# State-space stage: softplus as one ScalarE function, and another order of the head and the boundary

## The edit

Softplus of a chunk becomes one ScalarE activation that reads PSUM and adds the bias; the table loads around it move. Delta times xc stays, for chunks 0 and 1 on VectorE before the steps, for 2 and 3 on GpSimd inside them. In the head three of the four gates move behind the first broadcast of B. At the boundary the projections of the first three chunks of sequence 1 go into the last two steps of sequence 0, and the skip operations of sequence 0 go behind the first product of sequence 1. The PSUM banks and semaphore counts follow. In attention two hardware loops are written out. The core of the diff:

```diff
-SOFTPLUS_AT = ((2, 4, 6, 8, 10, 11, 12, 13), (1, 2, 3, 4, 6, 7, 8, 9))
+LATE_INPUT_AT = (2, 4)
 MAMBA_OUT = ((1, 6), (2, 3))
-XP_BANKS, Z_BANKS, DELTA_BANKS = ((4, 5, 0, 2), (7, 1, 6, 7)), ((3, 4, 0, 6), (7,) * 4), ((6, 5, 3, 4), (0, 7, 4, 5))
-DT_BANK, BC_BANK = (6, 1), (2, 6)
+XP_BANKS, Z_BANKS, DELTA_BANKS = ((4, 5, 0, 2), (7, 1, 6, 7)), ((3, 4, 5, 6), (7,) * 4), ((0, 2, 3, 6), (0, 7, 1, 6))
+DT_BANK, BC_BANK = (6, 1), (5, 6)
+FIRST_GATES = 1 + 2 * (EC - 1)
...
+        def delta_input(eng, b, c):
+
+            return eng.tensor_tensor(dx[:, c * T:(c + 1) * T], delta_of[b][c], xc_of[b][c], ALU.mult)
...
+                def step_input(k, of=b):
+
+                    pe.wait_ge(s["xc"], of * EC + max(k + 1, 2 * of))
+                    return project(bank(DT_BANK[of]), WxdT, DTR, k, of)
+
+                def row_input(k, of=b):
+
+                    pe.wait_ge(s["xc"], of * EC + max(k + 1, 2 + of))
+                    return project(bank(BC_BANK[of]), WxbT, 96, k, of)
...
-                    self.mamba_input(0, 0)
-                    self.mamba_input(0, 1)
+                    for c in range(EC):
+                        self.mamba_input(0, c)
                     for n in range(LEAD - 2, LEAD):
                         self.side_piece(0, n)
-                    self.mamba_input(0, 2)
-                    self.mamba_input(0, 3)
                     step_input(0)
                     self.mamba_gate(0, 0)
                     step_input(1)
-                    self.mamba_gate(0, 1)
                     step_input(2)
                     step_input(3).then_inc(s["dt"], 1)
-                    row_input(0)
+                    for k in range(EC):
+                        last = row_input(k)
+                    last.then_inc(s["bc"], 1)
                     pe.wait_ge(s["dtT"], 1)
                     step_output(0)
                     step_output(1)
...
+                    pe.wait_ge(s["zs"], 1)
                     step_output(2)
                     step_output(3)
                 else:
-                    step_input(0)
-                    step_input(1)
-                    add_state(STEPS - 2, 0)
-                    step_input(2)
-                    for k in range(3):
-                        row_input(k)
                     step_input(3).then_inc(s["dt"], 1)
                     row_input(3).then_inc(s["bc"], 1)
                     pe.wait_ge(s["dtT"], 2)
                     pe.wait_ge(s["mul"], HEAD + 2 * STEPS)
-                    step_output(0)
-                    step_output(1)
-                    add_state(STEPS - 1, 0)
-                    pe.wait_ge(s["yr"], 4)
-                    step_output(2)
+                    for c in range(EC - 1):
+                        step_output(c)
+                    pe.wait_ge(s["left"], 3)
+                    pe.wait_ge(s["crows"], 2)
                     step_output(3)
+                    add_state(STEPS - 2, 0)
...
                 broadcast_b(0)
-                pe.wait_ge(s["abs"], (b + 1) * EC)
-                open_sums()
+                if b == 0:
+                    self.mamba_gate(0, 1)
+                    self.mamba_gate(0, 2)
+                    pe.wait_ge(s["delta"], EC)
+                    self.mamba_gate(0, 3)
+                    for n in range(LEAD, EARLY):
+                        self.side_piece(0, n)
+                else:
+                    add_state(STEPS - 1, 0)
+                    pe.wait_ge(s["delta"], 2 * EC)
                 for t in range(STEPS):
                     if t + 1 < STEPS:
                         broadcast_b(t + 1)
+                    if t == 1:
+                        if b:
+                            pe.wait_ge(s["yr"], 4)
+                        else:
+                            pe.wait_ge(s["zs"], 3)
+                        open_sums()
...
+                    if b == 0 and t == STEPS - 2:
+                        step_input(0, 1)
+                        step_input(1, 1)
+                    if b == 0 and t == STEPS - 1:
+                        step_input(2, 1)
+                        for k in range(EC - 1):
+                            row_input(k, 1)
...
-                    with pe.Fori(first, end) as g:
+                    for g in range(first, end):
...
-                    self.side_silu(0, 1)
                     self.mamba_input(0, 2)
                     self.mamba_silu(0, 0)
                     self.mamba_input(0, 3)
+                    self.side_silu(0, 1)
                     self.mamba_silu(0, 1)
                     gate(0)
                     self.mamba_silu(0, 2)
-                    gate(1)
                     self.mamba_silu(0, 3)
...
                     self.mamba_silu(1, 2)
                     self.mamba_silu(1, 3)
-                nc.scalar.preload_act_table_set("natural_log_exp_and_others")
                 act.wait_ge(s["dt"], b + 1)
                 nc.scalar.activation(dtT, bank(DT_BANK[b]), ACT.Copy).then_inc(s["dtT"], 1)
+                nc.scalar.preload_act_table(ACT.Softplus)
...
+                def softplus(c):
                     act.wait_ge(s["dl"], b * EC + c + 1)
...
+                    nc.scalar.activation(delta_of[b][c], bank(DELTA_BANKS[b][c]), ACT.Softplus,
+                                         bias=c_bdt[:, c:c + 1]).then_inc(s["delta"], 1)
 
                 def part(i, rows, src):
                     nc.scalar.activation(bc_stack[0:rows, :], src[0:rows, :], ACT.Copy).then_inc(s["part"], 1)
 
-                if b == 0:
-                    absolute(0)
-                    logarithm(0)
-                    absolute(1)
-                    logarithm(1)
                 act.wait_ge(s["bc"], b + 1)
                 part(0, 96, bank(BC_BANK[b]))
-                if b == 1:
-                    absolute(0)
-                    logarithm(0)
-                nc.scalar.activation(c_rows, bank(BC_BANK[b])[0:2 * DS, :], ACT.Copy).then_inc(s["crows"], 1)
-                if b == 1:
-                    absolute(1)
-                    logarithm(1)
+                softplus(0)
                 act.wait_ge(s["left"], 2 * b + 1)
                 part(1, 64, bc_rest)
-                if b == 0:
-                    absolute(2)
+                nc.scalar.activation(c_rows, bank(BC_BANK[b])[0:2 * DS, :], ACT.Copy).then_inc(s["crows"], 1)
+                softplus(1)
                 act.wait_ge(s["left"], 2 * b + 2)
                 part(2, 32, bc_rest)
-                if b == 1:
-                    absolute(2)
-                absolute(3)
-                if b == 0:
-                    raw_gate(2)
-                    raw_gate(3)
+                softplus(2)
+                softplus(3)
+                nc.scalar.preload_act_table_set("natural_log_exp_and_others")
                 act.wait_ge(a_ready, 2)
...
                         if base + t >= D_SLOTS:
                             act.wait_ge(s["scan"], HEAD + 2 * (base + t - D_SLOTS) + j + 1)
                         if n == 0:
-                            act.wait_ge(s[("dx", "dx_p")[half]], b * 2 + j + 1)
+                            act.wait_ge(s["delta"], b * EC + c + 1)
...
                     for i in range(2 * (1 - b), UNITS):
                         if step_of(b, up_end(i)) + 3 == t:
-                            if b == 1 and i == 0:
-                                act.wait_ge(s["sp"], 4 * 3 - 1)
-                            silu(i, {(0, 2): (2, 3), (1, 0): (0, 1), (1, 1): (2, 3)}.get((b, i), ()))
-                    if t in ((2, 8), (1, 5))[b]:
-                        logarithm(2 + t // 5)
-                        rounded(2 + t // 5)
+                            silu(i, {(0, 2): (1, 2, 3), (1, 0): (0, 1), (1, 1): (2, 3)}.get((b, i), ()))
+                    if b == 0 and t < 2:
+                        for c in ((1, 2), (3,))[t]:
+                            raw_gate(c)
...
+                def first_input(c):
+                    dve.wait_ge(s["delta"], b * EC + c + 1)
+                    delta_input(v, b, c).then_inc(s["dx"], 1)
+
+                if b == 1:
+                    dve.wait_ge(s["hc"], HEAD + STEPS - 1)
+                left(0, 64, bank(BC_BANK[b]))
+                first_input(0)
+                left(1, 32, bc_rest)
+                first_input(1)
+                dve.wait_ge(s["delta"], b * EC + 3)
...
                     times_b(t)
+                    if b == 1 and t == 0:
+                        add_skip(1, 0)
                     scan(t)
...
-                    with dve.Fori(half * HH // 2, (half + 1) * HH // 2) as g:
+                    for g in range(half * HH // 2, (half + 1) * HH // 2):
...
-                    if t in SOFTPLUS_AT[b]:
-                        softplus(*divmod(SOFTPLUS_AT[b].index(t), 4))
+                    if t in LATE_INPUT_AT:
+                        c = 2 + LATE_INPUT_AT.index(t)
+                        pool.wait_ge(s["delta"], b * EC + c + 1)
+                        delta_input(nc.gpsimd, b, c).then_inc(s["dx_p"], 1)
```

(75 more changed lines are left out.)

10 lines of the change are left out of this document (removed).

## What the kernel has to compute

```python
x = x + 0.5 * ffn(layernorm(x))
x = x + mamba(layernorm(x))
x = x + 0.5 * ffn(layernorm(x))
x = x + 0.5 * moe(layernorm(x))
x = x + attention(layernorm(x))
x = x + 0.5 * moe(layernorm(x))

def mamba(x):                      # 512 inner channels, 16 states, rank 128
    xp, z = split(x @ W_in.T)
    xc = silu(conv_b + causal_conv(xp, conv_w))      # 4 taps
    dt, Bm, Cm = split(xc @ W_x.T)
    delta = softplus(dt @ W_dt.T + b_dt)
    dA = exp(delta[..., None] * A)
    dBx = delta[..., None] * Bm[:, :, None, :] * xc[..., None]
    h_t = dA_t * h_(t-1) + dBx_t                     # over the tokens
    y = (einsum('bles,bls->ble', h, Cm) + xc * Dp) * silu(z)
    return y @ W_out.T
```

## Baseline

| | before |
|---|---|
| time, median of three | 843.04 us |
| profiled execution: span (its own time is not recorded apart from it) | 845.8 us |
| TensorE busy | 754.4 us, 89% |
| VectorE busy | 561.1 us, 66% |
| ScalarE busy | 407.3 us, 48% |
| GpSimd busy | 254.9 us, 30% |
| GpSimd multiplication by C, L2316 | 64 times, 2370 ns each |
| scan, L2005 | 128 times, 1204 ns each |
| multiplication by B, L1997 | 128 times, 682 ns each |
| decays, L1522 | 128 times, 712 ns each |

### Its profile

One profiled execution on the slowest core, in us unless ns is written; L12 is line 12 of the kernel. 1 busy time (PEld: TensorE's weight loads), 2 busy tenths in 40 slices (PEclk: granted clock), 3 DMA queues, 4 the chain that ended last, 5 costly groups with the idle time before them and its releaser, 6 DMA issues.

```text
span 845.8 us, 10714 instructions
## 1 busy us (share of the span) xinstructions
PE 754.4 (89%) x3807; PEld 522.9 (62%) x3823; DVE 561.1 (66%) x983; ACT 407.3 (48%) x600; POOL 254.9 (30%) x193
## 2 busy tenths in 40 slices
PE   4899979995789799999998999998789999788997
PEld 3587555652335366667876777775447776435775
DVE  4444699999969999975345547347854655953543
ACT  3354797666446876741232343351385432174221
POOL 0000059985436787960896000001000000000000
PEclk9899999999997999999998998999899999999999
DMA  8300022222101222216101000034000142000000
GB/s 287 109 2 1 2 63 76 73 74 66 50 27 44 66 71 70 76 50 189 43 1 21 1 1 1 13 76 111 28 2 1 52 108 66 3 27 1 1 0 26
DMA packets 30591, 41.75 MB, mean 49 GB/s; under 512 B 3753, under 2 KB 19955, under 8 KB 30515
## 3 DMA queue, kind: packets, MB, share of 16 engines
q1 hardware_dynamic: 29290, 40.91, 16.6%
q10 hardware_dynamic: 1252, 0.19, 0.2%
HBM read 36.73 MB, written 4.26 MB: 48 GB/s over the span
## 4 chain that ended last, share of the span: by engine, by line
PE 64%; DVE 14%; issue 8%; ACT 6%; DMA 5%; SPq 2%; POOL 1%; DVEq 0%; POOLq 0%; ACTq 0%
PE PS L501 34%; PE PS L868 7%; PE PS L601 3%; DVE PS L1997 3%; PE PS L1071 2%; PE PS L1054 2%; PE PS L832 2%; PE PS L646 2%; DVE shared L2005 1%; ACT shared L1580 1%; PE PS L751 1%; DMA scratch_k<-shared 1%; PE PS L852 1%; PE PS L459 1%; PE PS L936 1%
## 5 line engine op out<-in xcount | busy, mean ns | idle before, releaser
L2316 POOL TENSOR_TENSOR shared<-shared,route 128x1024 f32<-128x1024 f32 x64 | 151.4, 2370 | 78.5 <-DVE shared L2005 78.4
L501 PE MATMUL PS<-xnT,weights_r 128*128 128x256 f32 (+1 forms) x732 | 155.2, 359 | 0.5 <-issue 0.3
L501 PE MATMUL PS<-xnT,work_r 128*128 128x512 f32 (+1 forms) x596 | 153.0, 406 | 0.0
L2005 DVE TENSOR_TENSOR_SCAN shared<-shared,PS 128x512 f32<-128x512 f32 x128 | 148.8, 1204 | 0.0
L501 PEld LDWEIGHTS PS<-xnT,weights_r 128*128 128x128 f32 x732 | 114.1, 189 | 34.1 <-issue 20.6
L501 PEld LDWEIGHTS PS<-xnT,work_r 128*128 128x128 f32 (+1 forms) x596 | 112.5, 194 | 25.5 <-issue 1.3
L868 PE MATMUL PS<-shared,cf 128*128 128x512 f32 x256 | 123.3, 605 | 0.0
L1761 DVE TENSOR_TENSOR gated<-gated,PS 128x512 f32<-128x512 f32 (+1 forms) x52 | 35.7, 686 | 106.1 <-ACT gated L1239 106.1
L1239 ACT ACTIVATE gated<-PS 128x512 f32<-128x512 f32 (+1 forms) x52 | 31.1, 598 | 139.7 <-PE PS L501 132.0
L1522 ACT ACTIVATE shared<-shared,cols 128x512 f32<-128x512 f32 x128 | 83.6, 712 | 22.6 <-DVE shared L2005 18.8
L501 PE MATMUL PS<-weights_r,work_r 128*128 128x256 f32 (+1 forms) x624 | 89.5, 294 | 2.0 <-DVE work_r L1768 1.8
(11 more groups left out here) (232 smaller groups left out, 1083.2 us busy)
## 6 DMA issues: line engine op xcount, KB each, us to landing
route<-scratch_c SPq DMA_DIRECT2D x64, 256.0 KB, 3.2
shared<-in_L_ffn_W_dram SPq DMA_DIRECT2D x3, 1024.0 KB, 8.7
scratch_k<-shared SPq DMA_DIRECT2D x12, 128.0 KB
scratch_q<-shared SPq DMA_DIRECT2D x12, 128.0 KB
shared<-scratch_k SPq DMA_DIRECT2D x8, 192.0 KB
shared<-scratch_q SPq DMA_DIRECT2D x8, 192.0 KB
mamba_w<-in_L_ffn_w_dram SPq DMA_DIRECT2D x2, 704.0 KB, 5.3
beside<-in_L_ffn_w_dram SPq DMA_DIRECT2D x2, 704.0 KB, 7.7
```

Source lines behind the costliest of these rows:

```text
L501: last = nc.tensor.matmul(o, lhs[l], rhs[r], start=(start and i == 0), stop=(stop and i == 2))
L2005: v.tensor_tensor_scan(hst[:, (t % 2 * 2 + j) * T:(t % 2 * 2 + j + 1) * T], decay[t % D_SLOTS][:, j * T:(j + 1) * T], products[:, j * T:(j ...
L2316: nc.gpsimd.tensor_tensor(hc[:, u * 2 * T:(u + 1) * 2 * T].rearrange("p (c t) -> p c t", c=2), hst[:, (t % 2) * 2 * T:(t % 2 + 1) * 2 * T] ...
```

## Forecast, written ahead of the run

VectorE was taken to bound the kernel inside the steps, leaving gains only at the head and the boundary. 6.6 + 11 + 0.5 = 18 us, of which 17 were taken: 826 us, range 819 to 835.

## Timing with the edit

New time over old: 0.9871, so faster.

| | before | after |
|---|---|---|
| median time | 844.96 us (4 runs) | 836.08 us (4 runs) |
| lowest and highest | 842.71 to 849.75 us | 834.01 to 837.60 us |
| ratio to before, 95% interval | | 0.9871 [0.9826, 0.9917] |
| profiled execution, time and span | span 845.8 us | 837.51 us, span 835.7 us |
| VectorE busy | 561.1 us | 547.2 us |

The kernel is faster by 1.3%. The median of the first three runs of before happened to be low: over 41 later executions it is 846.77 us, and over all 13 executions of the changed kernel it is 835.24 us. By the ratio the gain is 10.9 us. The forecast took 17 us off 843.04: 836.08 lies 1.1 us above its range, while 0.9871 times 843.04 is 832.2 us and lies inside.

A forecast was written before the change was run, and what follows sets the result against it.

The forecast's parts named there:

- ScalarE's list: Head and boundary: three parts, one copy, four softplus at 0.69 us, a 1.28 us load and one Exp, 7.1 us.
- The loops of attention written out: Attention: writing out its loops was put at 0 to 1 us.
- nothing to win inside the steps: The 32 steps of a sequence: VectorE works 34.62 of 35 us, and the change takes work only from ScalarE and GpSimd.
- the head, 6.6 us forecast: Before the first scan of sequence 0: it starts near 105.4 instead of 112.10, 6.6 us earlier.
- the boundary, 11 us forecast: Between the two sequences: the first scan comes about 11 us earlier than 257.74, after 7.1 us of ScalarE work.
- (a): Boundary: VectorE's last scan ended at 237.24 and the next starts at 257.74, a gap of 20.5 us.
- (b): Boundary: most matmuls run inside the last steps, two products are left, so dt can be copied near 237.
- (c): Boundary: table in at 239, ScalarE's 7.1 us end near 246.2 to 247; the two skip operations fall into VectorE's wait.
- The strongest way to the other side: Softplus far slower than 0.69 us or table reloads per call, plus gates inside first steps: about 850 us; slower, chance 0.03.

The follow-up runs named there:

- Three moves on TensorE alone: Changed kernel with fourth gate and side pieces behind B's second broadcast, state of step 28 before step 31's broadcast, state of step 30 before delta's last product: 833.36 us, ratio 0.9843.

## Review

### Why the prediction was right in its direction and too large

The changed kernel takes 0.987 of the time before, 10.9 us less; the forecast was 17 us less, with a chance of 0.90 for more than 1%. In what follows the copy of dt is the ScalarE copy that begins ScalarE's work for softplus, and ScalarE's list is what stands in its queue behind it: the parts of B, four softplus, the table load and the first decay.

- **Cause of the gain.** It lies where no scan runs: before the first scan of sequence 0 and at the boundary between the two sequences. By the second scan the head had given 5.0 us (110.49 against 115.52). The boundary, from the start of the last scans of sequence 0 to the first scan of sequence 1, fell from 22.8 to 15.1 us in the profiled pair. Set against an execution whose TensorE had full clock there (21.3 us; the kernel before with only the loops of attention written out), the change gives 6.2 us. 5.0 and 6.2 us make 11.2, beside the 10.9 us that were measured.

- **Which part did it.** The softplus function in the old order (with the loops of attention written out too) took 0.9942 of the time, about 5 us, nearly all of it at the boundary: from the copy of dt to the first scan 10.95 us instead of 15.16, as VectorE's six operations per chunk go. In the head it gave 0.6 us only, since VectorE then waited 2.34 us for a broadcast behind gates and side pieces in TensorE's queue. The new order gave the rest: 4.4 us in the head (1.7 ahead of the copy of dt, 2.7 between it and the second scan) and 2.0 us at the boundary (1.7 ahead of the copy, 0.3 behind it). The loops of attention written out changed nothing (ratio 1.0000, interval 0.9966 to 1.0034), where the forecast allowed 0 to 1 us.

- **Right: nothing to win inside the steps.** VectorE works 34.59 of 35 us there after the change, 34.62 before; GpSimd's 15 us less over the whole kernel is worth nothing: the steps of the second sequence took 113.9 us before and 114.2 us after.

- **Near, in part by luck: the head, 6.6 us forecast.** The first scan came 5.9 us earlier, and a softplus activation took 0.67 us where the forecast had put 0.69. ScalarE's list was sized well, 7.1 us forecast and 6.9 measured. Its start was not: it was put right behind where the copy of dt used to end (98.2). The copy ended 1.7 us sooner than that (96.50), and the list began 2.8 us behind it (99.33), after the load of the softplus table and a wait for TensorE's projection of B and C, neither of which was in the sum. The two errors largely cancel. Not foreseen either was that three gates and two side pieces would hold up the second broadcast: 0.7 us of wait. With the fourth gate and the pieces behind that broadcast the wait was gone and the second scan came 0.84 us sooner.

- **Wrong: the boundary, 11 us forecast, 6.2 us measured between executions at full clock, 7.8 us in the profiled pair.** Three steps were off. (a) The gap of 20.5 us was taken as the kernel's own; 1.6 us of it was TensorE at half level (granted clock 0.57 from 229 to 233 us, 1.00 in an execution of a kernel with the same code there). (b) The copy of dt was put 0.2 us before the end of the last scan, because most projections run inside the last steps. It came 2.1 us after it (233.72 against 231.67). TensorE is busy without a gap from the last step but one to that copy, so moving products inside this stretch is worth nothing: with the projections put back behind the steps the boundary was the same to 0.01 us. (c) The way from the copy of dt to the first scan was summed as ScalarE's list, 9.2 to 10 us, and the skip operations were said to fall into VectorE's wait. It took 10.69 us. The list itself was sized well (6.8 us from its start to the end of the first decay, against 7.1), and it was done 8.7 us after the start of the copy, but the scan came 2.0 us later: it waited for TensorE's first broadcast and last state, and then for the skip. With the skip cut to 8 columns it took 9.63 us; with the 1.28 us table load away it took 10.68 us; with every softplus computed twice 10.89 us. So at the boundary the skip costs 1.06 us and the table load nothing.

- **The step that failed** is thus to take the list of one engine for the length of a wait that several engines end. Its own length was right; TensorE set when it could begin, and at the boundary TensorE and the skip, not the list, released the scan. Three moves on TensorE alone shortened the boundary by 3.0 us and the head by 0.8 us, with ScalarE's list untouched, and brought the kernel to 830.90 us beside 834.51 us for the changed one on the same chip.

- **The last 3 us of the trace are no effect of the change.** The lead was 13.0 us at the last scan and 10.1 us at the end, with the granted clock at 0.57 from 652 to 660 us, where it had been full in the profiled execution before. In further executions of the changed kernel the same stretch of work, from the last scan to the end, took 474.0 and 473.7 us, as before (474.2), against 477.1 us in that one. Why the clock falls in one execution and not in another was not tried.

- **The strongest way to the other side did not come:** the softplus activation takes 0.67 us like its neighbours, and one table load of 1.28 us serves four of them.

### What to carry to other kernels

Where several engines take turns in a short serial stretch, look for the row that ends each wait of the engine that matters; a sum over one queue is only a lower bound, and a product moved within a stretch of a queue that has no gap wins nothing, while one moved out of it, to where the queue sits idle, won its length here. When one engine gets faster, read the in-order queue of the next for work that isn't urgent (here states and a gate that stood ahead of what VectorE or ScalarE awaited): three such moves gave 3.6 us. Before taking a gap from one trace as the size of a term, look at the granted clock beneath it and at a second execution: one and the same boundary took 15.1 us in two executions and 16.8 us in a third.

### What the runs showed of the hardware

- A softplus activation of 128x512 from PSUM with a bias column takes 669 ns, as an Abs with the same operands did (0.66 to 0.69 us); a table load takes 1.28 us, and the next activation starts 0.01 us later.
- The same instructions took 8 us more or less from one execution to the next (480 and 472 us behind the last scan, mean granted clock 0.96 and 0.98). In 41 executions of before the time ran against the mean clock with a correlation of -0.74, from 842.55 us (median at 0.972 or more) to 847.73 us (below 0.966): a spread half as large as the whole gain of this change.
